# A gated expert kernel: one power per ratio, the second root as a product, and new orders on four engines

**Profile.** The page is one execution under the profiler, slowest core; times in us unless marked ns, Lnnn a source line. Parts: engine busy times, 40 slices in busy tenths (PEclk is TensorE's granted clock), DMA queues, the critical chain, the costliest instruction groups (busy, mean ns, idle before and its releaser), DMA issues.

```text
span 106.5 us, 2202 instructions
## 1 busy us (share of the span) xinstructions
PE 95.1 (89%) x738; PEld 81.2 (76%) x738; DVE 83.8 (79%) x244; ACT 71.8 (67%) x158; POOL 58.8 (55%) x102
## 2 busy tenths in 40 slices
PE   0996699998799999999999999999999999999940
PEld 0344358977656977889879998999989999898930
DVE  1499999999892999999668499999959669397510
ACT  5003999999899899935635919997839658395000
POOL 6163679899988589968777302361705206051141
PEclk9999999999999999999999999999999999999997
DMA  0899399889991962410387999999999601001011
GB/s 26 255 323 317 119 380 355 295 243 307 375 346 26 298 200 96 167 33 6 98 292 292 289 358 371 350 368 358 362 409 344 240 5 45 5 0 49 6 49 49
DMA packets 14602, 22.66 MB, mean 213 GB/s; under 512 B 1287, under 2 KB 13063, under 8 KB 13568
## 3 DMA queue, kind: packets, MB, share of 16 engines
q1 hardware_dynamic: 13824, 20.46, 56.3%
q0 software_dynamic: 768, 2.07, 5.5%
HBM read 20.46 MB, written 2.10 MB: 212 GB/s over the span
## 4 chain that ended last, share of the span: by engine, by line
PE 53%; DVE 30%; issue 4%; POOL 4%; DMA 4%; POOLq 1%; SPq 1%; DVEq 0%
PE bk L1428 27%; PE bk L1439 13%; PE bk L1441 6%; DVE am L805 4%; DMA x<-in_x 4%; DVE x L886 3%; DVE am L752 2%; DVE am L758 2%; PE bk L1375 2%; DVE st L729 2%; DVE wide_a L826 2%; PE bk L1412 2%; POOL wide_a L376 1%; POOLq L38 1%; DVE prio L901 1%
## 5 line engine op out<-in xcount | busy, mean ns | idle before, releaser
L498 POOL DMA_INDIRECT out<-xrow,sidx x8 | 13.7, 1713 | 30.5 <-DVE xrow L1052 29.1
L1428 PE MATMUL bk<-rows_w,w_sb 128*128 128x128 f32 x192 | 23.1, 276 | 0.1
L1428 PEld LDWEIGHTS bk<-rows_w,w_sb 128*128 128x128 f32 x192 | 22.2, 192 | 0.4 <-DVE rows_w L992 0.2
L1439 PE MATMUL bk<-w2p,hh 128*128 128x512 f32 x56 | 20.9, 411 | 0.3
L1441 PE MATMUL bk<-w2p,hl 128*128 128x256 f32 x56 | 15.7, 281 | 0.0
L590 ACT ACTIVATE w2p<-w_sb 128x1024 fp32r<-128x1024 f32 x12 | 12.2, 1053 | 5.0 <-PE bk L1441 5.0
L1040 DVE TENSOR_TENSOR hl<-bk,hh 128x512 fp32r<-128x512 f32 x16 | 10.8, 687 | 5.4 <-ACT hh L611 5.4
L1031 DVE TENSOR_TENSOR w2p<-w_sb,w2p 128x1024 fp32r<-128x1024 f32 (+1 forms) x13 | 14.4, 1137 | 0.3
L1247 PE MATMUL bk<-identb,upper 128*128 128x512 bf16 x38 | 11.0, 429 | 2.7 <-POOL upper L311 2.7
L1439 PEld LDWEIGHTS bk<-w2p,hh 128*128 128x128 f32 x56 | 10.6, 189 | 2.8 <-issue 0.6
L604 ACT ACTIVATE bk<-bk 128x512 f32<-128x512 f32 x16 | 9.4, 585 | 3.6 <-PE bk L1428 3.6
(11 more groups left out here) (177 smaller groups left out, 225.3 us busy)
## 6 DMA issues: line engine op xcount, KB each, us to landing
w_sb<-in_w SPq DMA_DIRECT2D x12, 1024.0 KB, 6.8
x<-in_x SPq DMA_DIRECT2D x4, 256.0 KB, 4.1
cw<-in_ctx_gu SPq DMA_DIRECT2D x4, 256.0 KB, 4.9
cw<-in_w SPq DMA_DIRECT2D x1, 1024.0 KB, 5.5
out<-x SPq DMA_DIRECT2D x4, 256.0 KB, 2.5
x<-in_w SPq DMA_DIRECT2D x1, 1024.0 KB, 5.2
wide_a<-in_w SPq DMA_DIRECT2D x1, 1024.0 KB, 5.0
wide_b<-in_w SPq DMA_DIRECT2D x1, 1024.0 KB, 8.5
```

The costliest lines, as they stand in the source:

```text
L498: nc.gpsimd.indirect_dma_start(out_rows, bass.IndirectOffsetOnAxis(ap=sidx[:, e:e + 1], axis=0), yo[:, e % 2, :], None, bounds_check=last_ ...
L1428: ins = nc.tensor.matmul(HB[e % 2][:, m, n * C:(n + 1) * C], wv[:, k, f:f + P], xgT[:, e % B, k], start=(k == 0), stop=(k == K - 1))
L1439: nc.tensor.matmul(YB[e % 2], hh[:, e % 2, n], w2p[:, e % 2, n].rearrange("p a d -> p (a d)"), start=(n == 0), stop=False)
```

**Timings so far.**

| | before |
|---|---|
| time, median of 3 (lowest to highest) | 108.26 us (108.21 to 108.39) |
| span of the profiled execution | 106.5 us |
| TensorE products | 95.1 us (89%) |
| VectorE | 83.8 us (79%) |
| ScalarE | 71.8 us (67%) |
| GpSimd | 58.8 us (55%) |
| chain that ended last | TensorE 53%, VectorE 30%, issue 4%, GpSimd 4%, DMA 4% |

**Computes.**

```python
def _smooth_quant_linear(x, w):
    amax_x = jnp.max(jnp.abs(x), axis=0)
    amax_w = jnp.max(jnp.abs(w), axis=0)
    s = jnp.sqrt(jnp.maximum(amax_x, EPS) / jnp.maximum(amax_w, EPS))
    s = jnp.maximum(s, EPS)
    xs = x / s
    ws = w * s
    x_scale = jnp.maximum(jnp.max(jnp.abs(xs), axis=-1, keepdims=True), EPS) / QMAX
    w_scale = jnp.maximum(jnp.max(jnp.abs(ws), axis=-1, keepdims=True), EPS) / QMAX
    x_q = jnp.clip(jnp.round(xs / x_scale), -QMAX, QMAX)
    w_q = jnp.clip(jnp.round(ws / w_scale), -QMAX, QMAX)
    return x_q @ w_q.T * x_scale * w_scale.T
...
x = x + jnp.tanh(g_xattn[0]) * _L0_xattn_ref(_layernorm(x, axis=-1), fside_BxS2xS2_0, ctx_1024)
x = x + jnp.tanh(g_ffn[0]) * _L0_ffn_ref(_layernorm(x, axis=-1), L0_ffn_w_gate, L0_ffn_w1, L0_ffn_w2)
```

**Patch.** On GpSimd the power 0.5 is no longer computed by a power: the power -0.5 is taken, and its product with the ratio gives the other root. Each scale has its own semaphore, and ScalarE waits for the one that it uses. The router products write 64 columns (the 8 gate columns, eight times over) where they wrote 8; the first 8 are read, and the next product writes over the rest. The constant `powers` and its two memsets go. The calls of the four computing engines stand in another order (the list of the DMA queue on SyncE is kept); of fillers, 25 become 23 in the first part and 13 become 6 later. Cut to its core:

```diff
             def root1(b):
                 pool.wait_ge(ratio1_ready, b + 1)
-                nc.gpsimd.tensor_tensor(sc1[:, b].rearrange("p (a k) -> p a k", a=2),
-                                        ra1[:, b].unsqueeze(1).to_broadcast([P, 2, K]), powers[:],
-                                        ALU.pow).then_inc(scale1_ready, 1)
+                nc.gpsimd.tensor_tensor(sc1[:, b, 0:K], ra1[:, b], mhalf[:], ALU.pow).then_inc(scale1_ready[0], 1)
+
+            def root1_w(b):
+                pool.wait_ge(scale1_ready[0], b + 1)
+                nc.gpsimd.tensor_tensor(sc1[:, b, K:2 * K], ra1[:, b], sc1[:, b, 0:K], ALU.mult).then_inc(scale1_ready[1], 1)
+
+            def root2_w(b):
+                pool.wait_ge(scale2_ready[0], b + 1)
+                nc.gpsimd.tensor_tensor(sc3[:, b, 1:2], ra2[:, b:b + 1], sc3[:, b, 0:1], ALU.mult).then_inc(scale2_ready[1], 1)
...
             def root2(b):
                 pool.wait_ge(ratio2_ready, b + 1)
-                nc.gpsimd.tensor_tensor(sc3[:, b], ra2[:, b:b + 1].to_broadcast([P, 2]), powers[:, :, 0],
-                                        ALU.pow).then_inc(scale2_ready, 1)
+                nc.gpsimd.tensor_tensor(sc3[:, b, 0:1], ra2[:, b:b + 1], mhalf[:, 0:1], ALU.pow).then_inc(scale2_ready[0], 1)
...
             def scale2(b):
-                act.wait_ge(scale2_ready, b + 1)
+                act.wait_ge(scale2_ready[0], b + 1)
                 nc.scalar.activation(aw[:, b, 0], a_sb[:, b], ACT.Identity, scale=sc3[:, b, 0:1])
+                act.wait_ge(scale2_ready[1], b + 1)
                 nc.scalar.activation(aw[:, b, 1], dw[:, b], ACT.Identity,
                                      scale=sc3[:, b, 1:2]).then_inc(scaled2, 1)
...
-            silu(1)
+            scale2(0)
             silu(2)
-            scale2(0)
             move1(3)
             move_row1(3)
+            tanh_gates()
...
             move2(0)
+            quantise2(2)
             move2(1)
-            quantise2(2)
             quantise2(3)
...
-            split_high(0, 0)
             square2(2)
             square2(3)
-            gelu_table()
+            split_high(0, 0)
+            split_high(0, 1)
+            split_high(1, 0)
             first_turned()
-            split_high(0, 1)
             gelu(0, 0)
...
             gelu(1, 1)
             hidden_high(1, 1)
+            gelu_table()
             turned(3)
...
-                        ins = nc.tensor.matmul(bk[b][:, 1, T + j * E:T + (j + 1) * E], xs1[:, b, k, j * P:(j + 1) * P],
-                                               swg[:, b, k], start=(k == 0), stop=(k == K - 1))
+                        ins = nc.tensor.matmul(bk[b][:, 1, T + j * E:T + j * E + RE * E], xs1[:, b, k, j * P:(j + 1) * P],
+                                               swg[:, b, k].unsqueeze(1).to_broadcast([P, RE, E]), start=(k == 0),
+                                               stop=(k == K - 1))
...
-            fill(0, 1, 3)
+            fill(0, 1, 2)
             turn4(1)
-            fill(1, 1, 6)
+            fill(1, 1, 4)
+            turn4(2)
             turn5(0)
-            fill(2, 1, 3)
-            turn4(2)
+            turn4(3)
             turn5(1)
-            turn4(3)
             product2(0)
             product2(1)
             turn5(2)
-            fill(3, 1, 1)
             turn5(3)
             positions(0)
+            product2(2)
             positions(1)
-            product2(2)
             product2(3)
...
             expert_out(0, 0)
+            slots_turn(1)
             expert_out(0, 1, 0, 1)
             expert_out(0, 1, 1, 1)
-            slots_turn(1)
+            hidden(1, 0)
...
+            last_out_high()
             last_out_low()
-            last_out_high()
```

More of the change, by code:

```diff
@@ L35, in gated_smoothquant_moe_kernel @@
     NW1, NW2 = 5, 5
+    RE = 8
     ctx = ExitStack()
@@ L62, in gated_smoothquant_moe_kernel @@
         slot_no = sb("slot_no", [P, C])
-        powers = sb("powers", [P, 2, K])
         mhalf = sb("mhalf", [P, J])
@@ L201, in gated_smoothquant_moe_kernel @@
         tx_ready, ratio1_ready = sem("tx_ready"), sem("ratio1_ready")
-        scale1_ready, gate_w_ready = sem("scale1_ready"), sem("gate_w_ready")
+        scale1_ready, gate_w_ready = [sem("scale1x_ready"), sem("scale1w_ready")], sem("gate_w_ready")
         scaled1, t2_ready = [sem("scaled1x"), sem("scaled1w")], [sem("t2x_ready"), sem("t2w_ready")]
@@ L208, in gated_smoothquant_moe_kernel @@
         silu_ready, act_ready = sem("silu_ready"), sem("act_ready")
-        ratio2_ready, scale2_ready = sem("ratio2_ready"), sem("scale2_ready")
+        ratio2_ready, scale2_ready = sem("ratio2_ready"), [sem("scale2x_ready"), sem("scale2w_ready")]
         scaled2, t4_ready, q2s_ready, recip2_ready = sem("scaled2"), sem("t4_ready"), sem("q2s_ready"), sem("recip2_ready")
@@ L352, in root1 @@
                 pool.wait_ge(ratio1_ready, b + 1)
-                nc.gpsimd.tensor_tensor(sc1[:, b].rearrange("p (a k) -> p a k", a=2),
-                                        ra1[:, b].unsqueeze(1).to_broadcast([P, 2, K]), powers[:],
-                                        ALU.pow).then_inc(scale1_ready, 1)
+                nc.gpsimd.tensor_tensor(sc1[:, b, 0:K], ra1[:, b], mhalf[:], ALU.pow).then_inc(scale1_ready[0], 1)
[5 more added lines that the diff above has]
+                nc.gpsimd.tensor_tensor(sc3[:, b, 1:2], ra2[:, b:b + 1], sc3[:, b, 0:1], ALU.mult).then_inc(scale2_ready[1], 1)
             def gate_w(b):
-                pool.wait_ge(scale1_ready, b + 1)
+                pool.wait_ge(scale1_ready[1], b + 1)
                 if b == 0:
@@ L432, in _ @@
             root1(0)
+            root1_w(0)
             root1(1)
+            root1_w(1)
             root1(2)
@@ L436, in _ @@
             shift1(3)
+            root1_w(2)
             norm1(3)
             gate_w(0)
+            round1(0, 0)
+            gate_w(1)
             round1(0, 1)
-            gate_w(1)
-            round1(0, 0)
             root1(3)
+            gate_w(2)
+            root1_w(3)
+            more_consts()
             round1(1, 0)
-            more_consts()
-            gate_w(2)
             round1(1, 1)
             round1(2, 1)
+            gate_w(3)
             round1(2, 0)
             act_product(0)
-            gate_w(3)
             round1(3, 1)
             root2(0)
+            root2_w(0)
             round1(3, 0)
@@ L456, in _ @@
             root2(1)
+            root2_w(1)
+            row_part(0)
             root2(2)
-            row_part(0)
-            row_part(1)
             act_product(3)
+            root2_w(2)
             round2(0)
             root2(3)
+            root2_w(3)
             round2(1)
+            row_part(1)
+            row_part(2)
             scales_out(0)
             scales_out(1)
-            row_part(2)
+            round2(2)
+            scales_out(2)
+            scales_out(3)
             row_part(3)
-            scales_out(2)
-            round2(2)
-            scales_out(3)
             round2(3)
@@ L473, in _ @@
             norm2(0, 0)
+            rstd2(1)
             norm2(0, 1)
-            rstd2(1)
             norm2(1, 0)
@@ L478, in _ @@
             rstd2(2)
+            rstd2(3)
             norm2(2, 0)
-            rstd2(3)
             norm2(3, 0)
@@ L521, in scale1 @@
             def scale1(b, a):
-                act.wait_ge(scale1_ready, b + 1)
+                act.wait_ge(scale1_ready[a], b + 1)
                 for k in range(K):
@@ L628, in _ @@
             norm1(2)
+            scale1(0, 0)
             scale1(0, 1)
-            scale1(0, 0)
+            scale1(1, 1)
             scale1(1, 0)
-            scale1(1, 1)
-            scale1(2, 1)
-            quantise1(0, 1)
             scale1(2, 0)
             quantise1(0, 0)
+            quantise1(0, 1)
+            scale1(2, 1)
             quantise1(1, 0)
@@ L640, in _ @@
             move1(0)
+            scale1(3, 0)
             scale1(3, 1)
-            scale1(3, 0)
             quantise1(2, 1)
@@ L646, in _ @@
             silu(0)
+            move1(1)
             quantise1(3, 1)
-            move1(1)
             move1(2)
             quantise1(3, 0)
+            silu(1)
             move_row1(2)
-            silu(1)
+            scale2(0)
             silu(2)
-            scale2(0)
             move1(3)
             move_row1(3)
+            tanh_gates()
             scale2(1)
@@ L660, in _ @@
             scale2(2)
-            tanh_gates()
             quantise2(1)
@@ L681, in _ @@
             hidden_high(0, 1)
+            half_logits()
+            split_high(1, 1)
             turned(1)
-            half_logits()
-            split_high(1, 0)
             turned(2)
-            split_high(1, 1)
             gelu(1, 0)
@@ L715, in link @@
                 dve.wait_ge(dve_c, mark(ins))
-            nc.vector.memset(powers[:, 0], -0.5)
-            nc.vector.memset(powers[:, 1], 0.5)
             nc.vector.memset(mhalf[:], -0.5)
```

(142 more changed lines are left out.)

**Outcome.** Slower: a run takes 0.97% more time than it did.

The changed kernel takes 109.52 us (median of 7 runs, 109.06 to 110.08) where the kernel before took 108.39 us beside it: a ratio of 1.0097, with a 95% interval of 1.0072 to 1.0123. It is slower by about 1.1 us. Ratios use fast runs alone: a run over 1.5% above the fastest of its kernel is left out, which befell two of the twelve runs (109.57 and 110.17 us) of one later kernel, whose median of 108.55 us is over all twelve. The profiled execution has a span of 107.9 us, 1.4 us over the one before.

The account below looks back on a forecast made before the run. Up to about 48 us a chain mostly over VectorE, then ScalarE; from there TensorE, busy almost without a gap until 102.3 us. 108.26 - 0.7 - 0.2 + 0.5 = 107.9 us, range 107.2 to 108.7.

Parts of the forecast that it names:

- credited with nothing: First layer: no gain from the earlier activation scale, as ScalarE had no idle time before its scaling and VectorE leads.
- the credit of 0.7 us: Between 26 and 41 us: filling two ScalarE idle pieces and dropping three TensorE fillers (0.66 us) overlap, gaining 0.7, not 1.3.
- two of its idle pieces: ScalarE between 26 and 41 us: idle 0.32 and 0.35 us, ended by a VectorE product and a TensorE turn, fillable.
- The end: Kernel end: with the low part last, both last sums stand behind TensorE's last products, 0.5 us more.
- The credit of 0.2 us at the first expert: First expert: the early turn of the slots fills a TensorE gap, gaining 0.2 us.
- The price of nothing for 64 columns: Router products on TensorE: 64 columns cost nothing, since 8-column and 128-column products both follow each other at 0.11 us.
- the price of a one-element power: GpSimd roots: one element estimated at about 0.54 us, from four at 1.01 us and two at 0.70 us.
- The table load: Between first hidden product and its gelu: 1.28 us load exposed and earlier gain absent gives 109.2 us; expected to hide.

Follow-up runs that it names:

- one later kernel: New operations in the old orders, with two held VectorE guard steps in other forms, against the kernel before: 108.55 us, ratio 0.9996 (0.9969 to 1.0024).

**Why the prediction was wrong.**

It forecast 107.9 us with a range to 108.7; 109.52 us were measured.

**The main cause is that small VectorE steps wait for GpSimd.** In the first layer two guards (steps that keep a magnitude at or above EPS) of two elements per partition, which alone take 0.15 us, took 0.55 us each because a rounding of GpSimd had started within 0.1 us ahead of them; VectorE leads the chain there. With three guards written one element at a time and nothing else changed, the ratio fell from 1.0097 (1.0072 to 1.0123) to 1.0031 (1.0002 to 1.006), two thirds of the loss. That the new operations cost nothing apart from it is shown from the other side, to within 0.3%: the new roots, products and wide router products in the old orders took 1.0108 of the time before, and with the held steps in other forms 0.9996. The Trainium skill's page "SBUF — State Buffer" says in "Who interferes with whom" that a VectorE instruction in a two-port mode, which `tensor_scalar` can enter, and one of GpSimd exclude each other, and that the second to issue waits until the first is done. The trace agrees: a guard ends at 22.93 us, the rounding that started ahead of it at 22.90. By the Trainium skill's page "VectorE: DVE Perf Modes", section "Mode 2×_2P — use both read ports for one tensor", that mode splits an operand's outermost dimension over both read ports. A guard of one element per partition would leave it nothing to split, which fits the two such steps that ran inside a rounding in 0.22 us; no run shows the mode itself.

**The step that failed: in the first layer the faster root was credited with nothing, as if it could also cost nothing.** That root and product end sooner than the double power (0.92 us beside 0.98 us, from the start of batch 3's power to the start of the rounding behind it, in the old orders) was taken as harmless because VectorE led the chain and ScalarE had no idle time in front of its scaling. But in the traces of the two kernels 0.06 us was enough to carry a rounding from 0.01 us behind a guard to 0.05 us ahead of it, and the guard from 0.15 to 0.59 us. In the changed orders it is other guards that are hit.

**The second step that failed: the credit of 0.7 us for ScalarE's idle time and TensorE's fillers did not come.** Its reading of the chain was wrong: it took ScalarE as the second engine of the chain up to 48 us and priced two of its idle pieces, but the chain of the kernel before has no step of ScalarE at all. Around the second of these pieces, at 35 us, it runs over TensorE and VectorE (start us, us, what):

```profile
34.93 0.35 PE bk L1337 x4
35.28 0.50 PE bk L1323 x4
35.81 0.69 DVE am L865
```

Of what was credited only three fillers (0.66 us) stood on it. With them gone, the chain of the changed kernel runs over ScalarE instead:

```profile
33.61 1.04 ACT wide_b L581 x4
34.66 0.40 ACT wide_b L572
35.05 0.40 ACT wide_b L574
35.50 0.66 PE bk L1338 x4
```

Removing fillers left waits in their place: TensorE's turns (transposes) of the second layer wait for ScalarE's scaled weights (TensorE's timeline of the changed kernel).

```profile
31.49 0.66 PE L1338 MATMUL bk<-ident,wide_b 128*128 128x128 f32 x4 [0.68 <-ACT wide_b L574]
...
33.67 0.66 PE L1338 MATMUL bk<-ident,wide_b 128*128 128x128 f32 x4 [0.66 <-ACT wide_b L574]
...
35.50 0.66 PE L1338 MATMUL bk<-ident,wide_b 128*128 128x128 f32 x4 [0.39 <-ACT wide_b L574]
...
36.80 2.07 PE L1360 MATMUL bk<-wT,intsT 128*128 128x266 f32 x8
```

The last of these turns starts 0.36 us later than before (35.50 beside 35.14 us), in a kernel that was 1.28 us late at the first silu product's magnitude, so some 0.9 us was made up by there. But the second layer's products, which before started right behind that turn at 35.61 us, now stand behind one more group of turns and start at 36.80 us, and VectorE waits 0.68 us for them at 37.98 us. The gain ended in a new wait. Even with the guards mended the front was 0.12 us behind the kernel before, and not 0.7 ahead; without the 0.38 us that VectorE still waited at the first turn in that execution it would have been at most 0.26 us ahead, an estimate from these two numbers. The times say the same: with the guards mended the ratio of 1.0031 is 0.3 us over the kernel before, the forecast was 0.4 us under it, and the 0.7 us between, uncertain by 0.3 us, is the size of this credit. How much of that the start took stays open.

**The end was right in mechanism and size.** It was priced at 0.5 us for a second sum behind the last product. From the last product's end to the start of the last sum it took 0.56 us, and 0.10 us with the old end, so 0.46 us.

**The credit of 0.2 us at the first expert, for a TensorE gap filled by an early turn, was right.** The delay falls from 1.19 us at the first hidden product to 0.96 us at the last expert's. The gap that was to be filled is gone: before, two products of the first expert started 0.42 us apart (53.45 and 53.87 us) where such pairs follow each other at 0.12, and in the changed kernel all of them do.

**The price of nothing for 64 columns held** (1.00 beside 0.96 us for eight products, and no loss in the time once the held steps had other forms), and so did the price of a one-element power, 0.55 us beside the estimate of 0.54.

**The table load, named as the strongest way to a slower kernel, hid as expected.** It ran from 49.05 to 50.33 us, ahead of the gelu's wait, which ended at 51.19. The loss came by ways that the prediction did not name, so that its 109.2 us for this case lies near the measured time is luck. That figure was the forecast plus the load's 1.28 us and still held the gain of 0.7 us that the case said would fail; without that gain it is 109.9 us.

**The start was not priced.** The first magnitude that VectorE takes of turned activations now stands ahead of work that used to cover its wait, and in the profiled execution it waited 0.74 us. With that one step moved back the kernel took 109.06 us. The intervals overlap, so its share of the mean stays open; the next section but one names what may change it from run to run.

The profiled spans add up: 1.19 us at the first hidden product, less 0.23 us at the first experts, and 0.46 us at the end make 1.42 us, beside 107.9 - 106.5 = 1.4 us.

**What to carry to other kernels.**

An engine off the chain can cost time when it gets faster: look at what its next instructions then run beside, and compare the duration of each short VectorE step with the shortest of its kind; one that is longer and ends just behind a GpSimd instruction was probably held by it. Such a step can be freed by its form (a reduction, one element per partition) without a change of any order. When a wait is to be filled by reordering, name what is pushed behind, here the second layer's products and the last sum.

**What the runs showed of the hardware that was not expected.**

The TensorE fillers at the start run at two rates, and the moment of the change differs between executions by more than the effect under study. Fillers of 512 columns start 0.43 us apart at first and 0.22 us apart later, which is 1.2 and 2.4 columns per ns, so the two clock levels of 1.2 and 2.4 GHz. In the eight profiles the change comes between 5.4 and 7.4 us, though the fillers ran without a gap from 2.63 to 2.65 us on in all of them. The granted clock reads 1.00 in both stretches, so it does not tell of it. TensorE by stretches of the changed kernel (us, TensorE busy and instructions running in it, granted clock, DMA share, GB/s):

```profile
6.00:6.50 0.50, 0.50 (x3) 1.00 1.00 338
6.50:7.00 0.50, 0.50 (x3) 1.00 1.07 332
7.00:7.50 0.50, 0.50 (x3) 1.00 1.16 269
```

And of the kernel that differs only in its last two groups of products (the low part first, as before), in its own execution:

```profile
5.50:6.00 0.50, 0.50 (x4) 1.00 0.43 119
6.00:6.50 0.50, 0.50 (x4) 1.00 0.87 279
```

In the first, 13 fillers held the first turn until 7.79 us, and VectorE waited 0.74 us for it; in the second they ended earlier, the turn started at 6.86 us, and VectorE did not wait (its magnitude started at 7.55 us, right behind the step ahead of it). The nine times of that kernel fall into two groups, four at 108.3 to 108.5 us and four at 109.2 to 109.8 us, with one at 109.0. That fits, but only one execution of each kernel has a profile, so it is argued and not shown.
